# Seven even copies of transposed probabilities on ScalarE, and new places for statistics, features and a first side

**Profile.** One profiled execution on the slowest core, in us unless ns is written; L12 is line 12 of the kernel. 1 busy time (PEld: TensorE's weight loads), 2 busy tenths in 40 slices (PEclk: granted clock), 3 DMA queues, 4 the chain that ended last, 5 costly groups with the idle time before them and its releaser, 6 DMA issues.

```text
span 323.3 us, 5719 instructions; the slowest of 8 cores (320.1 to 323.3 us)
## 1 busy us (share of the span) xinstructions
PE 301.8 (93%) x1956; PEld 254.3 (79%) x1956; DVE 236.3 (73%) x578; ACT 194.2 (60%) x419; POOL 112.0 (35%) x123
## 2 busy tenths in 40 slices
PE   1999999999999979899999989999999999999990
PEld 0778867887787646587788968999889998899990
DVE  2699677978978796877745994456965569659885
ACT  3477896979878976687841363246540265234564
POOL 6099259940000920027040720930007100165154
PEclk9999999999999978999999999999999999999996
DMA  6923775694332239100009400020000000000014
GB/s 143 243 85 86 178 191 127 191 281 110 91 76 73 50 79 296 58 3 1 3 0 244 139 2 0 0 75 0 1 2 0 0 3 0 0 2 1 0 51 146
DMA packets 17772, 24.49 MB, mean 76 GB/s; under 512 B 3280, under 2 KB 10960, under 8 KB 17744
## 3 DMA queue, kind: packets, MB, share of 16 engines
q1 hardware_dynamic: 17744, 24.13, 27.6%
HBM read 14.95 MB, written 1.57 MB: 51 GB/s over the span
## 4 chain that ended last, share of the span: by engine, by line
PE 79%; DVE 9%; issue 4%; ACT 3%; DMA 2%; POOL 1%; SPq 0%; POOLq 0%; DVEq 0%; ACTq 0%
PE bank L641 14%; PE bank L489 12%; PE bank L710 10%; PE bank L692 9%; PE bank L666 7%; PE bank L457 7%; PE bank L505 7%; PE bank L482 5%; PE bank L464 3%; DVE sm L1071 2%; DMA x_raw<-in_xT 2%; PE bank L685 1%; DVE pT L1080 1%; DVE stats L1106 1%; PE bank L617 1%
## 5 line engine op out<-in xcount | busy, mean ns | idle before, releaser
L822 ACT ACTIVATE sm<-sm,least 128x512 f32<-128x512 f32 x96 | 69.4, 724 | 14.8 <-DVE least L1071 13.9
L1071 DVE CUSTOM_DVE_ANT_0 sm<-bank,bias 128x512 f32<-128x512 f32 x96 | 65.2, 683 | 11.6 <-PE bank L482 10.8
L489 PE MATMUL bank<-ident,sm 128*128 128x128 f32 x384 | 59.4, 278 | 4.5 <-DVE pT L1080 4.2
L489 PEld LDWEIGHTS bank<-ident,sm 128*128 128x128 f32 x384 | 46.4, 142 | 20.7 <-issue 8.2
L1080 DVE COPY pT<-bank 128x512 f32<-128x512 f32 x48 | 32.9, 686 | 13.8 <-PE bank L489 13.8
L482 PE MATMUL bank<-k_stack,q_stack 96*128 96x512 f32 x96 | 41.9, 436 | 0.0
L457 PE MATMUL bank<-xs,weights 128*128 128x512 f32 x108 | 34.7, 441 | 7.2 <-ACT xs L795 7.2
L830 ACT COPY pT<-bank 128x512 f32<-128x512 f32 x48 | 27.7, 578 | 14.0 <-PE bank L489 13.7
L641 PE MATMUL bank<-xs,weights 128*128 128x512 f32 x108 | 29.4, 406 | 0.5 <-DVE xs L1141 0.5
L457 PEld LDWEIGHTS bank<-xs,weights 128*128 128x128 f32 x108 | 20.8, 207 | 11.1 <-issue 6.0
L1503 POOL TENSOR_TENSOR weights<-x_raw,weights 128x1152 fp32r<-128x1152 f32 x3 | 8.0, 2680 | 60.2 <-ACT weights L840 60.2
(11 more groups left out here) (174 smaller groups left out, 596.6 us busy)
## 6 DMA issues: line engine op xcount, KB each, us to landing
q_stack<-q_hi_part SPq DMA_DIRECT2D x40, 64.0 KB, 2.4
k_stack<-k_hi_part SPq DMA_DIRECT2D x40, 64.0 KB, 2.3
aT<-in_adjT SPq DMA_DIRECT2D x2, 1024.0 KB, 8.1
x_raw<-in_xT SPq DMA_DIRECT2D x6, 256.0 KB, 4.7
y<-in_x SPq DMA_DIRECT2D x2, 768.0 KB, 8.5
q_stack<-q_lo_part SPq DMA_DIRECT2D x20, 64.0 KB, 2.0
bias<-in_adj SPq DMA_DIRECT2D x1, 1024.0 KB, 8.8
k_stack<-k_lo_part SPq DMA_DIRECT2D x16, 64.0 KB, 2.0
```

The costliest lines, as they stand in the source:

```text
L489: last = nc.tensor.transpose(ps_t[T % 2][:, m * P:(m + 1) * P], sm[:, T % RING, m * P:(m + 1) * P], ident[:, :])
L822: nc.scalar.activation(tile, tile, ACT.Exp, bias=least[:, T % RING:T % RING + 1], scale=-1.0, accum_out=sums[G % 2][:, n, j:j + 1]).then_i ...
L1071: nc.vector.tensor_tensor_reduce(out=sm[:, T % RING, :], in0=ps_s[T % 3][:, :], in1=bias[u][:, t // HG, :], scale=1.0, scalar=BIG, op0=ALU ...
```

**Timings so far.**

| what | value |
|---|---|
| time, median of 3 | 324.86 us |
| profiled execution, its time | 325.02 us |
| profiled execution, span of its slowest core (core 1) | 323.3 us |
| spans of the eight cores | 320.1 to 323.3 us |
| mean granted TensorE clock, core 1 / the other cores | 0.981 / 0.989 to 0.993 |
| busy: TensorE, VectorE, ScalarE, GpSimd | 93%, 73%, 60%, 35% |
| chain that ended last: TensorE, VectorE | 79%, 9% |

**Task.**

```python
# x: (16, 512, 384), adj: (16, 512, 512)
def attention(x, adj, Wq, bq, Wk, bk, Wv, bv, beta):     # 12 heads of 32
    scores = einsum('bhqd,bhkd->bhqk', q, k) / sqrt(32) + beta * adj
    scores = where(adj > 0, scores, -9e15)
    return einsum('bhqk,bhkd->bhqd', softmax(scores), v)

def gnn(h, adj, W_left, W_right, W_lin, b_lin, ln_a, ln_b):   # 2 layers
    for l in range(2):
        m_left, m_right = h @ W_left[l].T, h @ W_right[l].T
        u = (h @ m_left^T) on the upper triangle and diagonal of adj, (h @ m_right^T) on the lower, / sqrt(384)
        e = exp(u) * adj
        ctx = (e / (sum(e) + 1e-10)) @ (h @ W_lin[l].T + b_lin[l])
        h = relu(layer_norm(ctx) * ln_a[l] + ln_b[l])
    return h

x = layernorm(x + attention(x, adj, ...))
x = layernorm(x + gnn(x, adj, ...))
```

**Modification.** ScalarE copies the transposed probabilities of tiles 60, 64, 66, 68, 76, 82 and 86 (at loop tile T = 64, 68, 70, 72, 80, 86 and 90); VectorE no longer does. The means move from T = 67 to 68, the normalisation from 69 to 70, the features from 71, 73, 75 to 71, 72, 74, the first side from 77 to 76, the transposed output of group 2 from 59 to 58, the low part of the last k from 63 to 62, and two weight copies of ScalarE from 60 and 82 to 62 and 84. Other numbers in the diff are the old ones written out. (A group is 16 tiles: `at(3, 15)` is 63.)

```diff
--- before.py
+++ after.py
@@ -255,24 +255,27 @@
     HI_K = {1: 5, 2: 14, 3: at(1, 12), 4: at(2, 12), 5: at(3, 14)}
     LO_K = {1: 5, 2: 15, 3: at(1, 13), 4: at(2, 13), 5: at(3, 15)}
 
+    PE_Q[5], PE_K[5] = (48, 49, 50), (59, 60, 61)
+    HI_Q[5], LO_Q[5], HI_K[5], LO_K[5] = 54, 55, 62, 62
     PE_V = (tuple(at(1, t) for t in (1, 2, 3)), tuple(at(2, t) for t in (1, 2, 3)),
-            (at(2, 15), at(3, 0), at(3, 1)), tuple(at(3, t) for t in (5, 6, 7)))
-    DVE_V = (at(1, 5), at(2, 5), at(3, 3), at(3, 9))
+            (47, 48, 49), (53, 54, 55))
+    DVE_V = (at(1, 5), at(2, 5), 51, 57)
     PE_V0 = ((5, 5, 6), (6, 7, 7), (8, 8, 9), (9, 9, 10))
     DVE_V0 = (7, 8, 10, 11)
     W_V = (1, 2)
 
     PE_PV = (14, 6)
     DVE_INVERT, ACT_O = 3, 8
-    PE_O = tuple(at(G + 1, 11) for G in range(GROUPS - 1))
+    PE_O = (27, 43, 58, 75, 91)
     ACT_X = (at(0, 13), at(0, 14), at(0, 15))
 
 
-    DVE_MOMENTS0 = (at(3, 15), at(4, 0), at(4, 1), at(4, 2))
-    DVE_NORM0 = at(4, 5)
-    PE_FEATURES0 = (at(4, 7), at(4, 9), at(4, 11))
-    PE_SIDES0 = tuple(at(4, 13) + 3 * s for s in range(2 * DC))
-    ACT_WEIGHTS = (at(3, 10), at(3, 12), at(5, 2))
+    DVE_MOMENTS0 = (63, 64, 65, 66)
+    DVE_MEANS0, DVE_NORM0 = 68, 70
+    PE_FEATURES0 = (71, 72, 74)
+    PE_SIDES0 = (76, 80, 83, 86, 89, 92)
+    ACT_EVEN = (60, 64, 66, 68, 76, 82, 86)
+    ACT_WEIGHTS = (58, 62, 84)
 
     def stacked_upto(stacked, G):
 
@@ -830,6 +833,14 @@
             nc.scalar.copy(pT[:, phase_buffer(T), j, :, :],
                            ps_t[1][:, :].rearrange("p (m q) -> p m q", m=NT)).then_inc(pt_odd, 1)
 
+        def copy_pT_even(T):
+            G, t = divmod(T, SUBS)
+            n, j = divmod(t, HG)
+            act.wait_ge(t_done, T + 1)
+            wait(act, pv_done, pairs_read(G, n))
+            nc.scalar.copy(pT[:, phase_buffer(T), j, :, :],
+                           ps_t[0][:, :].rearrange("p (m q) -> p m q", m=NT)).then_inc(pt_even, 1)
+
         def copy_o(G):
             act.wait_ge(pv_done, (G + 1) * PAIRS)
             wait(act, ot_done, G)
@@ -923,6 +934,8 @@
                 wait(act, rinv_done, G - 1)
             if T % 2 and T >= HG:
                 copy_pT(T - HG)
+            if T - HG in ACT_EVEN:
+                copy_pT_even(T - HG)
             for group, tile in HI_Q.items():
                 if T == tile:
                     part_hi(group, ps_w[0], q_done, bq_col, q_part, q_stacked, q_hi)
@@ -1344,7 +1357,7 @@
                 if T == DVE_V0[0]:
                     dve.wait_ge(bv_loaded, 16)
                 attention_value(0, DVE_V0.index(T))
-            if T % 2 == 0 and T >= HG:
+            if T % 2 == 0 and T >= HG and T - HG not in ACT_EVEN:
                 copy_pT(T - HG)
             if T in DVE_V:
                 attention_value(1, DVE_V.index(T))
@@ -1360,7 +1373,7 @@
                 normalise(G - 1)
             if T in DVE_MOMENTS0:
                 moments0(0, DVE_MOMENTS0.index(T))
-            if T == DVE_MOMENTS0[-1] + 1:
+            if T == DVE_MEANS0:
                 mean_var0(0)
             if T == DVE_NORM0:
                 layernorm0(0)
```

**Forecast.** TensorE was taken as the limit nearly everywhere, VectorE from 112 to 118 us. Some 2.0 us of gaps recovered, 0.3 behind and 0.5 from the clock made 2.8 us, so 322.1 us, range 320.4 to 324.4.

**After the run.** Run time went down by 0.96%.

The changed kernel takes 322.36 us in the median, against 324.96 us for the kernel before on the same chip, 2.6 us less. The ratio is 0.9904, with a 95% interval of 0.9878 to 0.9929; it leaves out one disturbed run of 358.68 us that the median of the four keeps. The profiled execution took 322.18 us, with spans of 319.0 to 320.4 us on the eight cores (320.1 to 323.3 before).

The account below looks back on a forecast made before the run.

Parts of the forecast that it names:

- What bound the kernel: TensorE nearly everywhere; from 112 to 118 us VectorE, busy all 6.00 us, with TensorE waiting 1.40 and 1.11 us for its copies.
- ScalarE had room, though little: At 112 to 118 us ScalarE was busy 4.09 of 6 us; each copy adds 0.58 us to its part of the chain.
- The copies' prices: Seven copies of 686 ns, 4.8 us, leave VectorE and cost ScalarE 578 ns each, 4.0 us.
- 2.0 of the 2.5 us of waits at 112 to 118 us would be recovered: In the stretch of the first graph's statistics, some 2.0 us of TensorE's 2.5 us of gaps are recovered.
- 0.3 us in all had been forecast: Behind the 112 to 118 us stretch, 0.3 us more is recovered.
- only fit the rhythm: The moved statistics and features only fit the new rhythm; no gain of their own is counted.
- features one tile apart cost some tenths: Two features placed one tile apart cost some tenths of a us of waiting on the shared bank.
- the later normalisation was given no value: The moved statistics were said only to fit the new rhythm; no term was counted for the normalisation's place.
- are worth nothing: The three later copies lie where TensorE is full, and are worth nothing.
- a smaller clock dip on the slowest core: The core ending last, at clock 0.56 from 118 to 124 us, gains 0.5 us from a smaller dip.

**Why the prediction was right in its total and wrong in where the time comes from.**

The forecast was 322.1 us; the kernel took 322.36 us. A stage is below the time on TensorE between the starts of two products of the probabilities with the values, which come at tiles 46, 62, 70, 78, 86 and 94, read on cores whose granted clock stays at 1.00 throughout.

**The main cause.** TensorE was the limit before, except in the 24 us around the first graph's statistics and features, where VectorE's in-order work held it up. The change helps because two things come together: seven copies leave VectorE, and the normalisation, the features and the first side get places that use the time that this frees. The stages from tile 46 to 94 became 2.28 us shorter (62.22 to 59.94). With the copies moved alone it was 0.67 us, with the places alone 0.05 (on the one core of eight whose clock stayed up); 1.56 us exist only with both. In time: copies alone gave a ratio of 0.9978, places alone 1.0038, both 0.9904.

**What bound the kernel** was read rightly: from 112 to 118 us VectorE was busy for all 6.00 us and TensorE for 3.50, with two waits of 1.41 and 1.10 us for VectorE's copies. Behind that stretch nothing absorbed the gain. The busy times also showed rightly that ScalarE had room, though little: from 118 to 124 us it is now busy for all 6.00.

**The copies' prices** were right: 41 instead of 48 copies on VectorE at 686 ns, ScalarE's at 578. The Trainium skill, VectorE: DVE Perf Modes, section on the TRN2 errata, gives for a copy from PSUM to SBUF 120 cycles plus one per element at 0.96 GHz on VectorE and 172 plus one per element at 1.2 GHz on ScalarE, which for 512 elements is an estimate of 658 and 570 ns; the trace agrees within 5% and 2%, and with the order of the two.

**The step that failed first: 2.0 of the 2.5 us of waits at 112 to 118 us would be recovered.** Only 0.84 us was: the waits shrank from 2.51 to 1.67 us, and two of the three that are left are for ScalarE's copies (0.91 and 0.32 us). ScalarE makes the first of these behind an exponential for whose input, VectorE's least, it had itself waited 0.72 us, so a copy that changes engines doesn't leave the chain that runs through both. The stage from tile 62 to 70 gave 0.58 us, and 0.59 with the copies moved alone; the rest of the gain came later, 0.79 us up to tile 78, 0.67 up to 86 and 0.08 up to 94, where 0.3 us in all had been forecast.

**The second: the new places "only fit the rhythm", and features one tile apart cost some tenths.** The wait of some tenths is there (0.73 us), but on balance the closer features gain. With features and first side put back the stages lost 0.98 us of the gain, with the side alone put back 0.22: closer features are worth some 0.76. A feature passes from TensorE to ScalarE to VectorE and back before the next may use the bank, and this round is not set by the distance in tiles, but by what stands ahead of its copies. With the features put back, ScalarE makes an exponential and a copy ahead of the second one's high part, which starts 1.96 us after the feature instead of 0.77; the third then follows the second after 3.35 us instead of 2.15, two tiles apart both times, and TensorE has waits of 0.66, 0.41 and 0.49 us up to tile 78. The waits of the changed kernel for the second and third feature, 0.73 and 0.15 us, were cheaper than these. The side gains because a part of it moved from the stage after tile 78, where TensorE is busy for 12.90 of 12.90 us, to the one before it, where TensorE waited.

**The third: the later normalisation was given no value.** Put back by one tile it costs 0.46 us of the stages, and 1.2 us in the stage up to tile 78 on three cores, whose clock fell. Its 1.65 us on VectorE then stand ahead of the least of tile 70, for which ScalarE waits, and the first feature's high part is late: it starts 4.78 us after the values product of tile 70 instead of 4.30. The round from the first feature to the second goes with this place: 3.13 us before, 3.12 with the normalisation alone put back (one tile apart), 2.06 in the changed kernel and 2.06 with the features put back (two tiles apart).

**The fourth: the three late copies "are worth nothing".** They are worth 0.5 us: with them on VectorE again, tile 78 to 86 takes 12.66 instead of 12.23 us. Before, TensorE was full there (12.90 of 12.90 us). The side that moved ahead leaves tile 79 without one, and with the late copies on VectorE TensorE then waits 0.22 us for the copy of tile 76. With the side at its old place the same copies gave nothing in that stage: 12.90 us with them on either engine.

**The clock.** The granted clock is a mean between the full 2.4 GHz (1.00) and the half, 1.2 GHz (0.50). It was forecast that a smaller clock dip on the slowest core gives 0.5 us. Before, the granted clock fell between 112 and 124 us on three of eight cores of the profiled execution (to 0.56 on the one that ended last); after, on two (0.77 to 0.95). From tile 62 to 78 the three cores with a fall took 25.95, 24.60 and 24.45 us before, against 24.34 without one, and the two after took 24.43 and 24.34 against 22.97: a fall cost 0.1 to 1.6 us before and 1.4 to 1.5 after. So the clock's part didn't vanish. The medians differ by 2.60 us and the stages by 2.28; but the ratio's interval stands for 2.3 to 4.0 us, so what is left for the clock may be nothing or over 1 us. The slowest core stood on average 1.13 us above the median core in 21 runs of the kernel before, taken for the experiments, and 1.10 us in three runs of the changed one, so no gain of the slowest core beyond that of the others is seen. The 0.5 us wasn't tested by itself and stays open. The Trainium skill, TensorE: Matmul & The Clock Gate, section on what is actually happening, says that "the default state is throttled, and activity releases the throttle"; the trace agrees in this, that the falls come in or behind stretches in which TensorE waited, though on six of eight cores of the changed kernel the same waits brought none. With the places alone, where TensorE waited most (1.26, 1.11, 1.67 and 0.73 us), seven of eight cores fell and the kernel became slower.

**A small gain that no step named** is 0.16 us from tile 46 to 62, present in every kernel with the new places. In that stretch the output's transposition moved from tile 59 to 58, and a weight copy of ScalarE from tile 60 to 62; neither was run alone, so the reason stays open. The one wait that is seen there, 0.21 us for VectorE's copy, is the same before and after.

So the total was right by luck. The first stretch was valued 1.2 us too high (2.0 us against 0.84 of waits), and this was made up by what had been valued at nothing or below: the features and the side (0.76 + 0.22 us), the normalisation (0.46) and the late copies (0.5). Each of these was measured by putting one part back, so they overlap and don't add up to the gain.

**What to carry to other kernels.**

Work taken off a full engine becomes time only if the bound engine gets something to do in its place: after moving work between engines, move the next jobs up as well, and try both changes together, since here one alone gave 0.67 us, the other 0.05 and both 2.28. Where jobs share a bank and go round three engines, count the length of a round (3.35 against 2.15 us from the second feature to the third) and what stands ahead of its copies on each engine, not the distance in tiles or the wait that is seen in it. In an in-order engine, put a long operation behind the short one for which another engine waits; one place in the wrong order cost 0.46 us here, and 1.2 us where the clock fell after it.

**What the runs showed of the hardware.**

The stages repeat from core to core within some 0.04 us as long as the granted clock is 1.00, far closer than the times of whole runs (323.7 to 325.86 us for the kernel before on one chip). A question of half a microsecond could be settled by them where the time's interval could not.

With the same program and the same waits (0.91, 0.32 or 0.33, and 0.44 or 0.45 us) the clock fell on two of eight cores and held on the other six. Core 5 of the changed kernel, which ended last:

```profile
core 5: us, PE busy (x) PEld busy (x) DVE busy (x) ACT busy (x) POOL busy (x), PEclk, DMA share, GB/s
112.00:118.00 6.00, 4.31 (x22) 3.28 (x21) 6.00 (x21) 5.59 (x14) 1.45 (x2) 0.83 0.45 102
118.00:124.00 6.00, 5.23 (x52) 3.15 (x51) 3.66 (x11) 4.54 (x12) 1.17 (x2) 0.88 0.95 330
```

Since the slowest of eight cores sets the time, a fall on one core is enough to show in it.
